# Attention over a head-wise softmax on one core: the Newton steps of four units taken together, and the context in two halves between the score matmuls

## The chip, the cores and the metric

One core of a Trainium2 chip runs the whole layer in one launch. The metric is the device time of that launch in microseconds. The clock of TensorE has two levels, 1.2 and 2.4 GHz; the profile gives the granted clock as a share of the higher one.

## The reference, cut to what matters

The layer is x + attention(layernorm(x)) + ffn(layernorm(x)) on 2048 tokens of 128 values, 16 heads of 8. The unusual part is the softmax: it goes over the axis of the heads, not over the keys.

```python
Q, K, V = proj(Wq, bq), proj(Wk, bk), proj(Wv, bv)   # (1, 16, 2048, 8)
scores = jnp.einsum('bhqd,bhkd->bhqk', Q, K) * scale
attn = jax.nn.softmax(scores, axis=1)                 # over the 16 heads
context = jnp.einsum('bhqk,bhkd->bhqd', attn, V)
return jnp.einsum('bsd,ed->bse', context, Wo) + bo
```

So for each pair of a query and a key there are a maximum over 16 heads, 16 exponentials, their sum z, and 16 products with 1/z. The feed-forward part (a shared expert and eight routed ones) is done before the attention loop and isn't touched.

## The kernel before, in words

**Units.** The attention is cut into units of 128 keys by 128 queries, all 16 heads. A query block has 512 queries (four query tiles), there are 4 blocks (`NB`), and in each block 16 key tiles; that is 256 units (`UNITS`). Unit u belongs to query tile u mod 4 (`QS` is 4). The loop body holds eight units (`BODY`), j is the place in it. Every engine runs its own `step(u0, j, ...)` once for each unit, and the engines meet through semaphores only. Each engine issues its instructions in the order in which they are written.

**One unit, engine by engine.**
- TensorE: `scores` writes the scores of 16 heads into four PSUM banks, four matmuls for each bank. Two of the four banks ("own", groups 0 and 1) alternate between units, the other two (groups 2 and 3) are shared by all units. `shift` subtracts the maximum with four matmuls of 512 columns. `z_sum` adds the last four partial sums of the exponentials into the bank `ps_z`, with four fp32 matmuls. `context` adds the products of probabilities and values into the bank `ps_c` with 16 fp32 matmuls, which the trace shows as 32.
- VectorE: `max_over_heads` (L617, a reduction over 2048 columns), `reciprocal` (two Newton steps on 128 columns, L622 and L625) and `probabilities` (L633, the exponentials times 1/z, 2048 columns).
- ScalarE: three exponentials (L470, L473 for the shared banks, L476 for the own ones), and `rough_reciprocal`, which takes 1/z roughly as exp(-ln z) (L452, L454).
- GpSimd: three additions that reduce 16 heads to four (L385, L388, L393).
- SP: it stages keys (`stage_k`, L276), queries (`stage_q`, L284) and values (`stage_v`, L289). The values of a key tile wait for a context that is four units back (`s_pv`), and whatever is next on the queue waits behind them.

**The order before.** TensorE in step u: shifts of u (they wait for the maximum of u, `s_m`), scores of u+1 into the shared banks (they wait for the exponentials of u), own scores of u+2, normalizer sum of u-1, context of u-2 (both wait for probabilities, `s_p`). VectorE in step u: maximum of u+1 (it waits for its scores, `s_sc`), Newton steps of u-1, probabilities of u-1. The exponentials have four buffers (`EBUF`).

**The bank `ps_z`.** It holds the sum, the first Newton product and the reciprocal of one unit in three of its quarters. TensorE, ScalarE and VectorE all use it, and semaphores keep them from using it at the same time.

**Ends of blocks.** After the last context of a block, ScalarE copies `ps_c` (`context_out`), TensorE projects it (`project`), and VectorE adds it to the result (`finish`). The context that comes next clears the bank first (`opens`).

Of the kernel before, what the change touches and what calls it, by code (L numbers as in the profile page):

```python
# [7 lines left out]
ALU = mybir.AluOpType  # L8
# [22 lines left out]
EBUF = 4  # L31
# [17 lines left out]
def layer_kernel(nc, x_in, w_in, down_in, cols_in, rows_in, out):  # L49
    with ExitStack() as ctx:  # L50
# [35 lines left out]
        q_parts = sb("q_parts_sb", [P, PARTS, S], BF16)  # L86
        k_parts = sb("k_parts_sb", [P, PARTS, S], BF16)
# [21 lines left out]
        r0 = sb("r0", [P, 2, P])  # L109
        ex = sb("ex", [P, EBUF, 2048])  # L110

# [99 lines left out]
        z_sum_of = ps_z[:, 0:P]  # L211
        newton_of = ps_z[:, P:2 * P]
        r_of = ps_z[:, 2 * P:3 * P]
# [188 lines left out]
        def _(act):  # L402
# [45 lines left out]
            def rough_reciprocal(u, par):  # L448

                act.wait_ge(s_z, u + 1)  # L450
                wait(act, s_r, u - 1)
                act.activation(ln_z[:, par, :], z_sum_of, ACT.Ln).then_inc(s_ln, 1)  # L452
                act.wait_ge(s_ln, u + 1)
                act.activation(r0[:, par, :], ln_z[:, par, :], ACT.Exp, scale=-1.0).then_inc(s_rr, 1)  # L454
# [8 lines left out]
            def step(u0, j, qb, pair, first):  # L463
                u = u0 + j
                par = j % 2
                e = ex[:, j % EBUF, :]

                wait(act, s_pv, u - EBUF + 1)
                act.wait_ge(s_sub2, u + 1)
                act.activation(e[:, 1024:1536], bank[bank_of(2, par)], ACT.Exp, scale=SCALE  # L470
                               ).then_inc(s_e2, 1)
                act.wait_ge(s_sub3, u + 1)
                act.activation(e[:, 1536:2048], bank[bank_of(3, par)], ACT.Exp, scale=SCALE  # L473
                               ).then_inc(s_e3, 1)
                act.wait_ge(s_sub01, u + 1)
                act.activation(e[:, 0:1024], own_heads(par), ACT.Exp, scale=SCALE).then_inc(s_e01, 1)  # L476
                if exists(u - 1):
                    rough_reciprocal(u - 1, (j - 1) % 2)
                if first and j == 1 and not (isinstance(qb, int) and qb == 0):
                    context_out(u - 2, qb - 1)  # L480

            blocks(act, step)
            rough_reciprocal(UNITS - 1, 1)
# [4 lines left out]
        def _(dve):  # L488
# [130 lines left out]
            def reciprocal(u, par):  # L619

                dve.wait_ge(s_rr, u + 1)
                dve.scalar_tensor_tensor(newton_of, z_sum_of, -1.0, r0[:, par, :],  # L622
                                         ALU.mult, ALU.mult).then_inc(s_nw, 1)
                dve.wait_ge(s_nw, u + 1)
                dve.scalar_tensor_tensor(r_of, newton_of, 2.0, r0[:, par, :],  # L625
                                         ALU.add, ALU.mult).then_inc(s_r, 1)

            def probabilities(u, j):

                r = r_of.unsqueeze(1).broadcast_to([P, H, P])  # L630
                dve.wait_ge(s_r, u + 1)
                e = ex[:, j % EBUF, :].rearrange("p (h n) -> p h n", n=P)
                dve.tensor_tensor(e, e, r, ALU.mult).then_inc(s_p, 1)  # L633
# [16 lines left out]
            def step(u0, j, qb, pair, first):  # L650
                u = u0 + j
                if exists(u + 1):
                    max_over_heads(u + 1, (j + 1) % 2)
                if exists(u - 1):
                    reciprocal(u - 1, (j - 1) % 2)
                    probabilities(u - 1, j - 1)
                if first and j == 1 and not (isinstance(qb, int) and qb == 0):
                    finish(qb - 1)

            blocks(dve, step)  # L660
            reciprocal(UNITS - 1, 1)
            probabilities(UNITS - 1, UNITS - 1)
# [4 lines left out]
        def _(pe):  # L667
# [132 lines left out]
            def context(u, k, opens, qb, pair):  # L800
# [13 lines left out]
                for i in range(4):  # L814
# [6 lines left out]
                ins.then_inc(s_pv, 1)  # L821

            def z_sum(u, k):
                pe.wait_ge(s_quad, u + 1)
                wait(pe, s_p, u)
                for h in range(4):
                    ins = pe.matmul(z_sum_of, ident[:, :],  # L827
# [21 lines left out]
            def step(u0, j, qb, pair, first):  # L849
                u = u0 + j  # L850
                later = first and not (isinstance(qb, int) and qb == 0)
                shift(u, j)
                if exists(u + 1):
# [16 lines left out]
            for n in (2, 1):  # L870
# [37 lines left out]
```

## Time and profile before

| | |
|---|---|
| three runs | 1433.14, 1438.35, 1439.28 us; median 1438.35 us |
| the profiled execution | 1437.51 us, of it a span of 1435.7 us from the first to the last instruction |
| mean granted clock of TensorE | 0.988 |

In the profile PE is TensorE's matmuls, PEld its weight loads (they overlap the matmuls), DVE is VectorE, ACT ScalarE, POOL GpSimd and SP SyncE; a q behind a name is the engine's sequencer. Times are microseconds where nothing else is said. The first 110 us hold the projections and the feed-forward part, the rest is the loop over 256 units.

### The profile page before, as it was taken

How to read it: one execution, taken by the hardware profiler on the slowest of the kernel's cores; microseconds unless marked ns; L12 is line 12 of the kernel's file. 1: busy time of each engine (PE TensorE's matmuls, PEld its weight loads, DVE VectorE, ACT ScalarE, POOL GpSimd, SP SyncE). 2: the span in 40 equal slices, each digit the busy share in tenths (PEclk: the TensorE clock that was granted, in tenths of full speed). 3: DMA queues.
4: the chain of work that ended last, by engine and by line, in shares of the span. 5: the costliest groups of instructions: out<-in, count | busy, mean ns of one | idle time of the engine just before them, and what ended most of it. 6: DMA issues, size and time to landing. Idle time of an engine off the chain costs nothing.

```text
span 1435.7 us, 38288 instructions
## 1 busy us (share of the span) xinstructions
PE 1222.9 (85%) x15776; PEld 823.0 (57%) x15776; DVE 1336.9 (93%) x1166; ACT 701.0 (49%) x1342; POOL 999.8 (70%) x808
## 2 busy tenths in 40 slices
PE   5998888888888888888888888888888888888886
PEld 3465555555555555555555555555555555555554
DVE  4547999999999999999998999999999999999996
ACT  2524555555555555555554555555554555555553
POOL 3506777777777777777776777777777777777774
PEclk9998999999999999999999999999999999999998
DMA  2410000000011000000011000000011000000000
GB/s 68 88 65 10 33 32 27 25 25 31 31 40 48 32 32 23 24 31 31 25 42 52 26 24 31 31 27 22 29 37 58 29 29 31 31 23 24 31 24 9
DMA packets 32979, 47.75 MB, mean 33 GB/s; under 512 B 14368, under 2 KB 18592, under 8 KB 32928
## 3 DMA queue, kind: packets, MB, share of 16 engines
q1 hardware_dynamic: 32352, 45.95, 9.3%
q10 hardware_dynamic: 576, 1.06, 0.3%
q8 instruction: 40, 0.66, 0.2%
q14 instruction: 11, 0.09, 0.0%
HBM read 26.03 MB, written 4.19 MB: 21 GB/s over the span
## 4 chain that ended last, share of the span: by engine, by line
PE 46%; ACT 24%; DVE 16%; issue 13%; DMA 1%; DVEq 0%; SPq 0%; ACTq 0%
PE context_bank L817 14%; ACT ex L476 13%; PE normalizers L827 13%; DVE mx L617 10%; PE scores L761 8%; ACT ex L470 8%; PE scores L791 5%; DVE ex L633 3%; ACT ex L473 2%; PE scores L743 1%; DVE normalizers L625 1%; PE scores L736 1%; DVE normalizers L622 1%; DMA x_sb<-x 1%; PE context_bank L725 1%
## 5 line engine op out<-in xcount | busy, mean ns | idle before, releaser
L633 DVE TENSOR_TENSOR ex<-ex,normalizers 128x2048 f32<-128x2048 f32 x256 | 585.3, 2286 | 8.8
L617 DVE TENSOR_REDUCE mx<-scores 128x128 bf16<-128x2048 f32 x256 | 584.5, 2283 | 7.9 <-PE scores L761 7.9
L385 POOL TENSOR_TENSOR hid<-ex 128x512 f32<-128x512 f32 x256 | 325.9, 1273 | 362.1 <-ACT ex L473 335.1
L761 PE MATMUL scores<-q_st,k_st 72*128 72x128 bf16 x4096 | 363.0, 222 | 174.7 <-ACT ex L476 139.4
L761 PEld LDWEIGHTS scores<-q_st,k_st 72*128 72x128 bf16 x4096 | 233.0, 98 | 386.3 <-ACT ex L470 137.3
L393 POOL TENSOR_TENSOR hid<-hid 128x512 f32<-128x512 f32 x256 | 326.6, 1276 | 20.1
L388 POOL TENSOR_TENSOR hid<-ex 128x512 f32<-128x512 f32 x256 | 324.3, 1267 | 0.0
L827 PE MATMUL normalizers<-hid,ident 128*128 128x128 f32 x2048 | 288.5, 284 | 5.1 <-DVE ex L633 5.1
L452 ACT ACTIVATE ln_z<-normalizers 128x128 f32<-128x128 f32 x256 | 71.1, 278 | 448.3 <-PE normalizers L827 448.3
L817 PE MATMUL context_bank<-ex,v_st 128*32 128x128 f32 x8192 | 278.4, 277 | 2.7 <-DVE ex L633 2.7
L791 PE MATMUL scores<-mx,neg_ident 128*128 128x512 bf16 x1024 | 267.8, 384 | 6.5 <-issue 3.0
L476 ACT ACTIVATE ex<-scores 128x1024 f32<-128x1024 f32 x256 | 263.8, 1030 | 0.5 <-PE scores L791 0.4
L827 PEld LDWEIGHTS normalizers<-hid,ident 128*128 128x128 f32 x2048 | 250.3, 193 | 6.3 <-issue 6.3
L470 ACT ACTIVATE ex<-scores 128x512 f32<-128x512 f32 x256 | 152.9, 597 | 200.7 <-PE scores L791 200.7
L817 PEld LDWEIGHTS context_bank<-ex,v_st 128*32 128x32 f32 x8192 | 209.1, 110 | 34.9 <-DVE ex L633 3.0
L473 ACT ACTIVATE ex<-scores 128x512 f32<-128x512 f32 x256 | 151.4, 591 | 0.0
L791 PEld LDWEIGHTS scores<-mx,neg_ident 128*128 128x128 bf16 x1024 | 79.7, 98 | 124.5 <-DVE mx L617 55.5
L625 DVE SCALAR_TENSOR_TENSOR normalizers<-normalizers,r 128x128 f32<-128x128 f32 x256 | 76.6, 299 | 8.7
L454 ACT ACTIVATE r<-ln_z 128x128 f32<-128x128 f32 x256 | 79.2, 310 | 8.1
L622 DVE SCALAR_TENSOR_TENSOR normalizers<-normalizers,r 128x128 f32<-128x128 f32 x256 | 74.5, 291 | 8.4 <-ACT r L454 7.9
L441 ACT ACTIVATE xn<-scores 128x512 f32<-128x512 f32 x20 | 11.9, 597 | 39.8 <-PE scores L736 39.8
L598 DVE TENSOR_TENSOR xn<-xn,scores 128x512 f32<-128x512 f32 x16 | 11.0, 688 | 15.7 <-PE scores L743 15.7
(114 smaller groups left out, 271.4 us busy)
## 6 DMA issues: line engine op xcount, KB each, us to landing
k_st<-k_parts SPq DMA_DIRECT2D x64, 288.0 KB
v_st<-v_pad SPq DMA_DIRECT2D x64, 256.0 KB, 2.4
q_st<-q_parts SPq DMA_DIRECT2D x48, 96.0 KB
k_parts<-k_parts_sb SPq DMA_DIRECT2D x12, 128.0 KB, 2.2
q_parts<-q_parts_sb SPq DMA_DIRECT2D x12, 128.0 KB, 2.2
x_sb<-x SPq DMA_DIRECT2D x4, 256.0 KB, 5.9
out<-hid SPq DMA_DIRECT2D x4, 256.0 KB, 2.4
w_sb<-w ACTq DMA_DIRECT2D x1, 640.0 KB, 7.7
```

The lines of the kernel that those rows point to most:

```text
L385: pool.tensor_tensor(sum2[:, j % 2, 0, :], e[:, 1024:1536], e[:, 1536:2048], ALU.add).then_inc(s_pair, 1)
L388: pool.tensor_tensor(sum2[:, j % 2, 1, :], e[:, 0:512], e[:, 512:1024], ALU.add).then_inc(s_pair, 1)
L393: pool.tensor_tensor(sum4[:, j % 2, :], sum2[:, j % 2, 0, :], sum2[:, j % 2, 1, :], ALU.add).then_inc(s_quad, 1)
L470: act.activation(e[:, 1024:1536], bank[bank_of(2, par)], ACT.Exp, scale=SCALE).then_inc(s_e2, 1)
L473: act.activation(e[:, 1536:2048], bank[bank_of(3, par)], ACT.Exp, scale=SCALE).then_inc(s_e3, 1)
L476: act.activation(e[:, 0:1024], own_heads(par), ACT.Exp, scale=SCALE).then_inc(s_e01, 1)
L617: dve.tensor_reduce(mx[:, par, :], all_heads(par), AX.X, ALU.max).then_inc(s_m, 1)
L633: dve.tensor_tensor(e, e, r, ALU.mult).then_inc(s_p, 1)
L761: ins = pe.matmul(dst[:, P * i:P * i + P], k_st[:, (k // QS) % 2, 4 * g + i, :], q_st[:, k % QS, 4 * g + i, :], start=(i == 0), stop=True, ...
L791: return pe.matmul(bank[bank_of(g, par)].rearrange("p (h n) -> p h n", n=P), neg_ident[:, :], m, start=False, stop=True, skip_group_check= ...
L817: ins = pe.matmul(ps_c[32 * jj:32 * jj + 32, P * s:P * s + P], v_st[:, (k // QS) % 2, h, :], ex[:, k % EBUF, P * h:P * h + P], start=False ...
L827: ins = pe.matmul(z_sum_of, ident[:, :], sum4[:, k % 2, P * h:P * h + P], start=(h == 0), stop=(h == 3))
```

## The change

It does two things at once.

1. The bank `ps_z` gets a quarter for each of four successive units (`z_of`). The Newton steps run once per four units, in place, on all 512 columns of the bank (`reciprocals`). The rough reciprocals get four buffers instead of two. VectorE's probabilities come four units after the maximum's step instead of one, so the exponentials get eight buffers (`EBUF = 8`); the room comes from `q_parts` and `k_parts`, which now lie in the upper four of them. VectorE waits in each step for the logarithm of u-1 before it touches the bank, and the normalizer sum waits for the probabilities of u-4.
2. The context comes five units late instead of two and is cut into two halves of eight matmuls. In step u the first half of the context of u-5 stands between the shifts of u and the shared scores of u+1, the second half between those scores and the normalizer sum. The normalizer sum moves ahead of the own scores. Where a block begins (`opens`, now j = 5) the context stays whole, at the end of the step.

```diff
-EBUF = 4
+EBUF = 8
...
-        z_sum_of = ps_z[:, 0:P]
-        newton_of = ps_z[:, P:2 * P]
-        r_of = ps_z[:, 2 * P:3 * P]
+        def z_of(k):
+
+            return ps_z[:, P * (k % QS):P * (k % QS) + P]
...
-            def rough_reciprocal(u, par):
+            def rough_reciprocal(u, k):
 
                 act.wait_ge(s_z, u + 1)
-                wait(act, s_r, u - 1)
-                act.activation(ln_z[:, par, :], z_sum_of, ACT.Ln).then_inc(s_ln, 1)
+                act.activation(ln_z[:, k % 2, :], z_of(k), ACT.Ln).then_inc(s_ln, 1)
                 act.wait_ge(s_ln, u + 1)
-                act.activation(r0[:, par, :], ln_z[:, par, :], ACT.Exp, scale=-1.0).then_inc(s_rr, 1)
+                act.activation(r0[:, k % QS, :], ln_z[:, k % 2, :], ACT.Exp, scale=-1.0).then_inc(s_rr, 1)
...
+            def reciprocals(u):
+
+                dve.wait_ge(s_rr, u + QS)
+                rough = r0[:, :, :].rearrange("p k n -> p (k n)")
+                dve.scalar_tensor_tensor(ps_z[:, :], ps_z[:, :], -1.0, rough, ALU.mult, ALU.mult
+                                         ).then_inc(s_nw, QS)
+                dve.wait_ge(s_nw, u + QS)
+                dve.scalar_tensor_tensor(ps_z[:, :], ps_z[:, :], 2.0, rough, ALU.add, ALU.mult
+                                         ).then_inc(s_r, QS)
+
+            def probabilities(u, k):
+
+                if k % QS == 0:
+                    dve.wait_ge(s_r, u + QS)
+                r = z_of(k).unsqueeze(1).broadcast_to([P, H, P])
+                e = ex[:, k % EBUF, :].rearrange("p (h n) -> p h n", n=P)
                 dve.tensor_tensor(e, e, r, ALU.mult).then_inc(s_p, 1)
...
                 u = u0 + j
                 if exists(u + 1):
                     max_over_heads(u + 1, (j + 1) % 2)
-                if exists(u - 1):
-                    reciprocal(u - 1, (j - 1) % 2)
-                    probabilities(u - 1, j - 1)
-                if first and j == 1 and not (isinstance(qb, int) and qb == 0):
+                if exists(u - QS):
+
+                    dve.wait_ge(s_ln, u)
+                    if j % QS == 0:
+                        reciprocals(u - QS)
+                    probabilities(u - QS, j - QS)
+                if first and j == QS and not (isinstance(qb, int) and qb == 0):
                     finish(qb - 1)
...
-            def context(u, k, opens, qb, pair):
+            def context(u, k, opens, qb, pair, part=None):
 
                 pe.wait_ge(s_p, u + 1)
...
             def z_sum(u, k):
                 pe.wait_ge(s_quad, u + 1)
-                wait(pe, s_p, u)
+                wait(pe, s_p, u - QS + 1)
...
+                opens = first and j == QS + 1
+                past = u - QS - 1
+
+                halves = exists(past) and not opens
                 shift(u, j)
+                if halves:
+                    context(past, j - QS - 1, False, qb, pair, 0)
                 if exists(u + 1):
                     pe.wait_ge(s_e2, u + 1)
                     scores(j + 1, 2)
                     pe.wait_ge(s_e3, u + 1)
                     scores(j + 1, 3).then_inc(s_sc, 1)
-                if later and j == 2:
+                if halves:
+                    context(past, j - QS - 1, False, qb, pair, 1)
+                if later and opens:
                     project(qb - 1)
+                if exists(u - 1):
+                    z_sum(u - 1, j - 1)
                 if exists(u + 2):
                     pe.wait_ge(s_e01, u + 1)
                     own_scores(u0, j, 2, qb, pair)
-                if exists(u - 1):
-                    z_sum(u - 1, j - 1)
-                if exists(u - 2):
-                    context(u - 2, j - 2, first and j == 2, qb, pair)
+                if exists(past) and opens:
+                    context(past, j - QS - 1, True, qb, pair)
```

## Rows read from the trace of the kernel before

**Rows 1.** The page, part 1: busy time, share of the span, instructions.

```profile
PE 1222.9 (85%) x15776; PEld 823.0 (57%) x15776; DVE 1336.9 (93%) x1166; ACT 701.0 (49%) x1342; POOL 999.8 (70%) x808
```

**Rows 2.** Stretches: length, busy by engine (instructions), granted clock, DMA share, GB/s.

```profile
125.00:400.00 275.00, 237.33 (x3252) 160.88 (x3253) 271.31 (x218) 139.80 (x270) 204.65 (x164) 1.00 0.08 28
```

**Rows 3.** Time line of one unit: start, length, engine, line, instruction [idle before].

```profile
697.87 2.29 DVE L633 TENSOR_TENSOR ex<-ex,normalizers 128x2048 f32<-128x2048 f32 x1
...
700.07 2.28 DVE L617 TENSOR_REDUCE mx<-scores 128x128 bf16<-128x2048 f32 x1
...
702.27 0.29 DVE L622 SCALAR_TENSOR_TENSOR normalizers<-normalizers,r 128x128 f32<-128x128 f32 x1
...
702.93 2.29 DVE L633 TENSOR_TENSOR ex<-ex,normalizers 128x2048 f32<-128x2048 f32 x1
...
704.89 0.62 PE L761 MATMUL scores<-q_st,k_st 72*128 72x128 bf16 x8 [0.52 <-ACT ex L476]
705.13 2.28 DVE L617 TENSOR_REDUCE mx<-scores 128x128 bf16<-128x2048 f32 x1
...
705.36 1.13 PE L827 MATMUL normalizers<-hid,ident 128*128 128x128 f32 x8
...
706.42 1.08 PE L817 MATMUL context_bank<-ex,v_st 128*32 128x128 f32 x32
706.53 0.28 ACT L452 ACTIVATE ln_z<-normalizers 128x128 f32<-128x128 f32 x1 [1.69 <-PE normalizers L827]
...
706.84 0.31 ACT L454 ACTIVATE r<-ln_z 128x128 f32<-128x128 f32 x1
...
707.47 0.55 PEld L791 LDWEIGHTS scores<-mx,neg_ident 128*128 128x128 bf16 x4 [0.24 <-DVE mx L617]
```

**Rows 4.** Waits from 600 to 1000 us: total, times, longest.

```profile
PE scores L761 <- ACT ex L476: 42.7, 76, 0.8
...
DVE mx L617 <- PE scores L761: 2.8, 1, 2.8
```

**Rows 5.** The chain that ended last, 700 to 712 us, by line.

```profile
by line: PE normalizers L827 24.2%; PE context_bank L817 20.6%; ACT ex L476 17.3%; PE scores L761 15.5%; ACT ex L470 9.9%; PE scores L791 6.3%; issue 6.2%; ACT ex L473 1.2%
```

**Rows 6.** Line 640: durations in ns (min/median/max), first and last start.

```profile
L640 DVE TENSOR_TENSOR hid<-x_sb,context_bank x4: 687/688/689, 450.8 to 1432.3; 128x512 f32<-128x512 f32 x4
```

**Rows 7.** The end of the loop: time line, then one of the stretches.

```profile
1418.10 1.48 PE L827 MATMUL normalizers<-hid,ident 128*128 128x128 f32 x8 [1.91 <-DVE ex L633]
...
1419.51 1.94 PE L817 MATMUL context_bank<-ex,v_st 128*32 128x128 f32 x32
...
1423.37 1.13 PE L827 MATMUL normalizers<-hid,ident 128*128 128x128 f32 x8 [1.92 <-DVE ex L633]
...
1425.86 2.29 DVE L633 TENSOR_TENSOR ex<-ex,normalizers 128x2048 f32<-128x2048 f32 x1
...
1428.20 1.26 PE L817 MATMUL context_bank<-ex,v_st 128*32 128x128 f32 x32 [2.68 <-DVE ex L633]
...
1418.70:1422.10 3.40, 2.75 (x37) 1.97 (x36) 1.76 (x3) 0.59 (x2) 1.93 (x2) 0.50 0.00 0
```

**Rows 8.** The beginning of the loop: TensorE's time line, then one of the stretches.

```profile
112.03 1.04 PE L791 MATMUL scores<-mx,neg_ident 128*128 128x512 bf16 x4 [0.78 <-DVE x_sb L646]
...
116.38 1.89 PE L791 MATMUL scores<-mx,neg_ident 128*128 128x512 bf16 x4 [1.09 <-DVE mx L617]
...
119.38 1.03 PE L761 MATMUL scores<-q_st,k_st 72*128 72x128 bf16 x8 [0.26 <-ACT ex L476]
120.21 2.02 PE L827 MATMUL normalizers<-hid,ident 128*128 128x128 f32 x8
...
115.00:125.00 10.00, 8.43 (x43) 5.29 (x41) 5.63 (x5) 4.70 (x8) 6.85 (x6) 0.50 0.00 1
```

**Rows 9.** SP's time line at a change of block, then one of the stretches.

```profile
432.52 0.76 SPq L276 DMA_DIRECT2D k_st<-k_parts  x1
...
440.00:442.00 2.00, 2.00 (x40) 1.88 (x42) 2.00 (x2) 0.42 (x2) 1.92 (x3) 1.00 0.04 16
```

More of the change, by code:

```diff
@@ L85, in layer_kernel @@
         ln_t = sb("ln_t", [P, 6, TT])
-        q_parts = sb("q_parts_sb", [P, PARTS, S], BF16)
-        k_parts = sb("k_parts_sb", [P, PARTS, S], BF16)
         rt = sb("rt", [P, 11, TT, E])
@@ L108, in layer_kernel @@
         ln_z = sb("ln_z", [P, 2, P])
-        r0 = sb("r0", [P, 2, P])
+        r0 = sb("r0", [P, QS, P])
         ex = sb("ex", [P, EBUF, 2048])
+        parts_room = ex[:, 4:8, :].bitcast(BF16).rearrange("p b n -> p (b n)")
+        q_parts = parts_room[:, 0:PARTS * S].rearrange("p (i n) -> p i n", i=PARTS)
+        k_parts = parts_room[:, PARTS * S:2 * PARTS * S].rearrange("p (i n) -> p i n", i=PARTS)
         kf, qf, rest = ex[:, 0, :], ex[:, 1, :], ex[:, 2:4, :]
@@ L477, in step @@
                 if exists(u - 1):
-                    rough_reciprocal(u - 1, (j - 1) % 2)
-                if first and j == 1 and not (isinstance(qb, int) and qb == 0):
-                    context_out(u - 2, qb - 1)
+                    rough_reciprocal(u - 1, j - 1)
+                if first and j == QS and not (isinstance(qb, int) and qb == 0):
+                    context_out(u - 1 - QS, qb - 1)
             blocks(act, step)
-            rough_reciprocal(UNITS - 1, 1)
+            rough_reciprocal(UNITS - 1, UNITS - 1)
             context_out(UNITS - 1, NB - 1)
@@ L617, in max_over_heads @@
                 dve.tensor_reduce(mx[:, par, :], all_heads(par), AX.X, ALU.max).then_inc(s_m, 1)
[L619 to L632, printed above, removed]
+            def reciprocals(u):
[11 more added lines that the diff above has]
+                e = ex[:, k % EBUF, :].rearrange("p (h n) -> p h n", n=P)
                 dve.tensor_tensor(e, e, r, ALU.mult).then_inc(s_p, 1)
@@ L653, in step @@
                     max_over_heads(u + 1, (j + 1) % 2)
-                if exists(u - 1):
-                    reciprocal(u - 1, (j - 1) % 2)
-                    probabilities(u - 1, j - 1)
-                if first and j == 1 and not (isinstance(qb, int) and qb == 0):
+                if exists(u - QS):
[3 more added lines that the diff above has]
+                    probabilities(u - QS, j - QS)
+                if first and j == QS and not (isinstance(qb, int) and qb == 0):
                     finish(qb - 1)
             blocks(dve, step)
-            reciprocal(UNITS - 1, 1)
-            probabilities(UNITS - 1, UNITS - 1)
+            reciprocals(UNITS - QS)
+            for u in range(UNITS - QS, UNITS):
+                probabilities(u, u)
             finish(NB - 1)
@@ L813, in context @@
                 s = k % QS
-                for i in range(4):
+                for i in range(4) if part is None else range(2 * part, 2 * part + 2):
                     for jj in range(4):
@@ L820, in context @@
                                         start=False, stop=True, skip_group_check=True)
-                ins.then_inc(s_pv, 1)
+                if part != 0:
+                    ins.then_inc(s_pv, 1)
             def z_sum(u, k):
                 pe.wait_ge(s_quad, u + 1)
-                wait(pe, s_p, u)
+                wait(pe, s_p, u - QS + 1)
                 for h in range(4):
-                    ins = pe.matmul(z_sum_of, ident[:, :],
+                    ins = pe.matmul(z_of(k), ident[:, :],
                                     sum4[:, k % 2, P * h:P * h + P], start=(h == 0), stop=(h == 3))
@@ L862, in step @@
                     own_scores(u0, j, 2, qb, pair)
-                if exists(u - 1):
-                    z_sum(u - 1, j - 1)
-                if exists(u - 2):
-                    context(u - 2, j - 2, first and j == 2, qb, pair)
+                if exists(past) and opens:
+                    context(past, j - QS - 1, True, qb, pair)
             blocks(pe, step)
             z_sum(UNITS - 1, BODY - 1)
-            for n in (2, 1):
+            for n in range(QS + 1, 0, -1):
                 context(UNITS - n, BODY - n, False, NB - 1, PAIRS - 1)
```

## The prediction

> **What bounds the kernel now.** I read the shares of the page first. VectorE is busy 1336.9 of the 1435.7 us, TensorE 1222.9 [rows 1]; two engines are near full, so a share alone decides nothing. The table by stretches comes next: from 125 us on VectorE is busy 271.31 of 275.00 us, and the stage is one loop of 256 equal units [rows 2]. The time line of one unit shows how it turns [rows 3]: on VectorE the maximum over heads starts at 700.07, the first Newton step at 702.27, the multiplication by the reciprocal at 702.93, the next maximum at 705.13. The period is 5.06 us, and no instruction starts more than 0.1 us from the end of the one before it. VectorE is full. Over 78 units its maxima waited only 2.8 us for scores, once [rows 4]. TensorE has one wait in each unit, 42.7 us over 76 times, for the exponentials that free the score banks [rows 4]. The chain of waits still runs mostly through TensorE and ScalarE [rows 5]: that chain is as long as VectorE's (the 0.24 us that its weight load waits for the maximum [rows 3] is all it has to spare), so a shorter VectorE alone would win little until TensorE's order changes too.
>
> **The order of the waits in the new code.** This decides the case, and it is read from the diff. VectorE in step u-1 does the maximum of unit u, then the multiplication of unit u-5. TensorE in step u waits for the maximum of u, does the four shifts, and then takes the first half of the context of u-5, which waits for the multiplication of u-5. That is the instruction that VectorE only begins when the maximum of u is done. Behind this wait in TensorE's order stand the shared scores of unit u+1, and VectorE's next instruction, the maximum of u+1, needs them. So the two engines take turns: multiplication, half a context, eight score matmuls, maximum, multiplication. Before, the context and the normalizer sums stand behind the scores of u+1, so that their wait for VectorE holds up nothing that VectorE needs next.
>
> **The price of the turn, at full clock.** From the end of a multiplication: 0.05 us until a context matmul starts (1425.86 plus 2.29 against 1428.20) [rows 7]; half a context, 0.53 us, as a whole one takes 1.05 us from 706.42 to the start of the shifts at 707.47 [rows 3]; eight score matmuls, 0.62 us as at 704.89 [rows 3]; and a handover back to VectorE, which I put at 0.04 us, an estimate from the one just named. Sum 1.24 us. Now the maximum starts 0.09 us before the nominal end of the multiplication (697.87 plus 2.29 against 700.07) [rows 3]. Each turn costs 1.33 us more. It happens in steps 5 to 254, which are 250, less four (5, 69, 133, 197) where the context is left whole and behind the scores: 246 turns, 327 us.
>
> **The Newton steps.** Removed: two instructions a unit, which with their gaps take 0.66 us (702.27 to 702.93) [rows 3], 256 times, 169 us. Added: two on 512 columns for every four units. No such instruction is in the trace. The lower bound is the form of 128 columns, 0.29 us, the upper one four of them, 1.20 us. I take 0.69 us, from the sum of a 512-column PSUM operand with one from SBUF [rows 6], plus a gap of 0.04 us (half of 0.66, less the 0.29 that one takes): 64 x 2 x 0.73 = 93 us. Net -76 us; the bounds shift it by -51 and +65 us. These steps lie on the path before and after.
>
> **What gets cover.** The new wait of VectorE for the logarithm of u-1: counted from the end of the multiplication, the scores have been issued by 1.05, the second half of the context by 1.58, the normalizer sum (1.13 us) ends at 2.7, the logarithm at 3.0 and the rough reciprocal at 3.35 [rows 3], while the maximum ends at 1.24 + 2.28 = 3.5. It costs nothing, with 0.2 us in hand before a Newton step and 0.5 elsewhere. The own scores move behind the normalizer sum; they are issued by 3.2, also before the maximum's end. The exponentials of u run beside the multiplication. Buffers: eight for the exponentials, read five units later, so ScalarE's wait for them is over long before. On SP's queue the values of a key tile wait for a context that now comes three steps later, and the next tile's keys are queued behind it; they then have a little over two periods, some 13 us, where after the transfer issued at 432.52 the DMA engines were down to a share of 0.04 from 440 us on [rows 9]. At a change of query block the queries are queued too; up to 5 us for each of three changes goes into the range. Block ends: the last result and the projection keep their places relative to each other, nothing changes beyond 2 us. Start and end: the first units have no multiplication, so VectorE idles for about 8 us, against some 4 us of waits now, and at the end the multiplications run on without the alternation whose gaps of 1.9 us TensorE's rows show [rows 7]; together +2 us, an estimate.
>
> Sum at full clock: 1435.7 + 327 - 76 + 2 = 1689 us of span, a period of 5.73 us and 0.36 us of Newton steps per unit.
>
> **TensorE's clock.** The new turn leaves TensorE idle in each unit: from the end of the shifts, 1.1 us after the maximum, to the end of the multiplication, 2.25 us after it; with the Newton steps, every fourth unit, to 3.7 us. That is 1.2 and 2.6 us. What such gaps do is in the trace. Around gaps of 0.78 and 1.09 us, before 112.03 and 116.38, the granted clock fell to 0.50, which is 1.2 GHz, and stayed there for 10 us although TensorE was busy 8.43 of them [rows 8]. At the end it fell to 0.50 after a gap of 1.91 us and was back at 2.4 GHz for the normalizer sum at 1423.37, 1.13 us long [rows 7]; the next gap of 1.92 us it survived. In the loop, with one gap of 0.52 us per unit [rows 3], it stays at 1.00 [rows 2]. The Trainium skill (TensorE: Matmul & The Clock Gate, section "Why this matters for your kernels") warns only of idle gaps longer than any of these; by it the clock would stay up, and that is the first rival below. The fall between 110 and 116 us speaks against relying on that rule.
>
> At 1.2 GHz a turn reads: 0.05; half a context 0.97 (1.94 a whole one, 1419.51 [rows 7]); scores 1.03; 0.04: the maximum starts at 2.09 instead of 1.24. Then the logarithm comes late as well: scores issued by 1.85 (0.83 from 119.38 to 120.21), second half by 2.82, normalizer sum 2.02 [rows 8], logarithm done at 5.16, where the maximum ended at 4.37. The multiplication ends at 7.49, so a turn costs 1.76 us more than at full clock, and about 0.35 us more before a Newton step. In all 246 turns that is 433 + 22 us: 2144 us. I take two units in five: gaps of over 1 us brought the clock down in two places of three, each time for one or two units, and a unit at the low clock leaves few gaps, so it climbs again. That adds 182 us: 1871 us of span, and with the 1.8 us around the span in the profiled execution (1437.5, which lies 0.8 us under the median of the three runs, 1438.35) some 1870 us.
>
> **Rivals.**
> - The clock stays at 2.4 GHz. For it: gaps shorter than 2 us survived once, and the matmuls from half a context to the own scores are dense. Against: 110 to 116 us. It gives 1690 us.
> - The clock stays at 1.2 GHz nearly throughout. For it: the 10 us from 115 to 125 us, dense and still low. Against: it came back both times. 2100 to 2150 us.
> - Not slower: TensorE's first half never waits, because the multiplication it needs is a unit older than I read. Then half a context takes the place of a wait for the exponentials of about its size (42.7 us over 76 [rows 4]), the Newton saving is free, and the 76 us come off: 1362 us. It decides if VectorE can finish the multiplication of u-5 before the maximum of u; the diff queues it after. Nothing in the profile speaks for it beyond the gap's being there.
> - The Newton steps of 512 columns cost four of 128: 65 us on top, 1935 us. It changes the size, not the sign.
>
> **How the numbers follow.** Turn with a clock that falls part of the time: 0.60, 1870 us, from 1720 to 2010 (one unit in ten to three in four). Full clock: 0.26, 1690. Low throughout: 0.08. Not slower: 0.04, and 0.02 for costs and gains that cancel within 0.5%, which is about what a measurement of this kernel can tell from no change. The range that leaves out the low clock throughout and the faster case is 1675 to 2010. Faster 0.04, same 0.02, slower 0.94.
>
> **What would show it.** In the changed profile: VectorE's maximum waits for the score matmuls in nearly every unit, 1.2 to 2.1 us each, 300 us or more in total, where 78 units now hold one such wait of 2.8 us [rows 4]; the first context matmuls of each unit, or their weight load, wait for the multiplication; VectorE's share falls from 93% to 70% or so; a Newton instruction takes near 0.69 us, and there are 128 of them; the table by stretches shows a granted clock of 0.8 or so in the loop, and wherever it is 1.00 four units take 24.4 us. Wrong would be: a maximum that follows its predecessor at once, or context matmuls that begin while the multiplication before them still has 2 us to run.

## The result, and the profile after

The changed kernel takes 1814.35 us (median of four runs, 1812.33 to 1818.72) against 1438.57 us: 1.2627 times the time before, with a 95% interval of 1.2588 to 1.2665. It is slower by 376 us. The profiled execution took 1818.72 us, of it a span of 1816.9 us.

The page's parts 1 and 2, which answer to [rows 1] (granted clock in tenths of 2.4 GHz):

```profile
PE 1349.3 (74%) x15776; PEld 919.0 (51%) x15776; DVE 1305.7 (72%) x782; ACT 701.3 (39%) x1342; POOL 997.1 (55%) x808
...
PEclk9898899889889988988888898899899898898988
```

VectorE is busy for 31 us less than before, and its share falls from 93% to 72%: it now stands still for over 500 us. The page's part 5 says for whom (group, count, busy, mean ns, idle before it and who ended that):

```profile
L620 DVE TENSOR_REDUCE mx<-scores 128x128 bf16<-128x2048 f32 x256 | 586.7, 2292 | 371.4 <-PE scores L770 371.4
...
L826 PE MATMUL context_bank<-ex,v_st 128*32 128x128 f32 x8192 | 372.6, 307 | 374.4 <-DVE ex L638 374.0
L638 DVE TENSOR_TENSOR ex<-ex,normalizers 128x2048 f32<-128x2048 f32 x256 | 584.0, 2282 | 59.2 <-ACT ln_z L455 57.0
...
L626 DVE SCALAR_TENSOR_TENSOR normalizers<-normalizers,r 128x512 f32<-128x512 f32 x64 | 44.8, 700 | 11.7 <-ACT r L457 4.4
L629 DVE SCALAR_TENSOR_TENSOR normalizers<-normalizers,r 128x512 f32<-128x512 f32 x64 | 44.8, 700 | 6.7
```

Two waits face each other: the maximum waits 371.4 us for score matmuls, in 252 of its 256 instances, and the context waits 374.0 us for the multiplication. That is the taking of turns. That the two sums are nearly the same is no part of this reading: in a plain turn the waits are 1.29 and 1.15 us, beside the Newton steps 2.22 and 2.99 us. Where before the chain lay mostly on TensorE and ScalarE [rows 5], it now passes from hand to hand (page, part 4):

```profile
DVE ex L638 32%; DVE mx L620 22%; PE context_bank L826 13%; PE scores L770 9%; PE normalizers L837 7%; DVE normalizers L629 3%; DVE normalizers L626 3%; PE scores L752 1%; ACT ln_z L455 1%; PE scores L745 1%; PE context_bank L734 0%; PE normalizers L734 0%; DMA x_sb<-x 0%; PE scores L688 0%; PE scores L800 0%
```

The time line shows a fourth unit with its Newton steps, then a plain one (compare [rows 3]):

```profile
900.00 2.29 DVE L620 TENSOR_REDUCE mx<-scores 128x128 bf16<-128x2048 f32 x1 [1.29 <-PE scores L770]
...
902.41 0.70 DVE L626 SCALAR_TENSOR_TENSOR normalizers<-normalizers,r 128x512 f32<-128x512 f32 x1
...
903.95 2.29 DVE L638 TENSOR_TENSOR ex<-ex,normalizers 128x2048 f32<-128x2048 f32 x1
...
906.37 1.08 PE L826 MATMUL context_bank<-ex,v_st 128*32 128x128 f32 x16 [2.99 <-DVE ex L638]
...
907.38 1.03 PE L770 MATMUL scores<-q_st,k_st 72*128 72x128 bf16 x8
...
908.45 2.29 DVE L620 TENSOR_REDUCE mx<-scores 128x128 bf16<-128x2048 f32 x1 [2.22 <-PE scores L770]
...
911.78 2.29 DVE L638 TENSOR_TENSOR ex<-ex,normalizers 128x2048 f32<-128x2048 f32 x1 [1.04 <-ACT ln_z L455]
...
915.36 2.29 DVE L620 TENSOR_REDUCE mx<-scores 128x128 bf16<-128x2048 f32 x1 [1.29 <-PE scores L770]
...
917.57 2.28 DVE L638 TENSOR_TENSOR ex<-ex,normalizers 128x2048 f32<-128x2048 f32 x1
...
919.90 0.64 PE L826 MATMUL context_bank<-ex,v_st 128*32 128x128 f32 x16 [1.15 <-DVE ex L638]
...
920.48 0.62 PE L770 MATMUL scores<-q_st,k_st 72*128 72x128 bf16 x8
...
921.13 2.29 DVE L620 TENSOR_REDUCE mx<-scores 128x128 bf16<-128x2048 f32 x1 [1.29 <-PE scores L770]
```

From 915.36 to 921.13 is a turn at full clock: 5.77 us (forecast 5.73), with a wait of 1.29 us before the maximum. The first six rows are the other kind: TensorE stands still for 2.99 us beside the Newton steps, and then half a context takes 1.08 us instead of 0.64 and eight score matmuls 1.03 instead of 0.62. The table by stretches gives the clock of just these parts:

```profile
902.00:906.00 4.00, 1.10 (x6) 0.31 (x4) 3.74 (x4) 2.28 (x4) 2.15 (x3) 0.98 0.29 98
906.00:912.50 6.50, 6.13 (x57) 4.78 (x58) 3.24 (x3) 0.59 (x2) 1.76 (x2) 0.50 0.05 19
912.50:926.00 13.50, 9.93 (x136) 6.44 (x138) 10.54 (x5) 7.18 (x13) 8.39 (x7) 0.99 0.00 0
```

The gap, then 6.5 us at 1.2 GHz, then 13.5 us at 2.4 GHz although the plain units in it have gaps of 0.71 to 1.16 us. Between 200 and 1300 us the mean granted clock is 0.89, so some 22% of the loop's time is at the lower level.

### The profile page after: what moved, and what is told of

Read it like the earlier page. It is cut to its first block, busy times and chain, and to the rows that moved or that the text cites. A ratio compares the mean times of both kernels' runs of the same rounds, so it can differ in the third digit from the quotient of the medians.

```text
span 1816.9 us, 38120 instructions
## 1 busy us (share of the span) xinstructions
PE 1349.3 (74%) x15776; PEld 919.0 (51%) x15776; DVE 1305.7 (72%) x782; ACT 701.3 (39%) x1342; POOL 997.1 (55%) x808
## 4 chain that ended last, share of the span: by engine, by line
DVE 60%; PE 34%; issue 3%; ACT 2%; DMA 0%; DVEq 0%; SPq 0%
DVE ex L638 32%; DVE mx L620 22%; PE context_bank L826 13%; PE scores L770 9%; PE normalizers L837 7%; DVE normalizers L629 3%; DVE normalizers L626 3%; PE scores L752 1%; ACT ln_z L455 1%; PE scores L745 1%; PE context_bank L734 0%; PE normalizers L734 0%; DMA x_sb<-x 0%; PE scores L688 0%; PE scores L800 0%
## 5 line engine op out<-in xcount | busy, mean ns | idle before, releaser
L620 DVE TENSOR_REDUCE mx<-scores 128x128 bf16<-128x2048 f32 x256 | 586.7, 2292 | 371.4 <-PE scores L770 371.4
L826 PE MATMUL context_bank<-ex,v_st 128*32 128x128 f32 x8192 | 372.6, 307 | 374.4 <-DVE ex L638 374.0
L826 PEld LDWEIGHTS context_bank<-ex,v_st 128*32 128x32 f32 x8192 | 215.5, 118 | 533.9 <-DVE ex L638 397.9
L770 PE MATMUL scores<-q_st,k_st 72*128 72x128 bf16 x4096 | 358.4, 237 | 2.2 <-ACT ex L479 0.5
L837 PE MATMUL normalizers<-hid,ident 128*128 128x128 f32 x2048 | 349.0, 322 | 8.0 <-DVE ex L638 8.0
L837 PEld LDWEIGHTS normalizers<-hid,ident 128*128 128x128 f32 x2048 | 295.2, 222 | 68.5 <-issue 66.9
L800 PE MATMUL scores<-mx,neg_ident 128*128 128x512 bf16 x1024 | 280.6, 399 | 59.4 <-DVE mx L620 56.0
L770 PEld LDWEIGHTS scores<-q_st,k_st 72*128 72x128 bf16 x4096 | 287.4, 107 | 71.5 <-issue 57.9
L800 PEld LDWEIGHTS scores<-mx,neg_ident 128*128 128x128 bf16 x1024 | 88.2, 104 | 162.6 <-DVE mx L620 88.8
L626 DVE SCALAR_TENSOR_TENSOR normalizers<-normalizers,r 128x512 f32<-128x512 f32 x64 | 44.8, 700 | 11.7 <-ACT r L457 4.4
L629 DVE SCALAR_TENSOR_TENSOR normalizers<-normalizers,r 128x512 f32<-128x512 f32 x64 | 44.8, 700 | 6.7
L752 PE MATMUL scores<-xnT,w_sb 128*128 128x512 f32 x40 | 24.0, 684 | 0.0
```

The lines of the kernel that those rows point to most:

```text
L620: dve.tensor_reduce(mx[:, par, :], all_heads(par), AX.X, ALU.max).then_inc(s_m, 1)
L770: ins = pe.matmul(dst[:, P * i:P * i + P], k_st[:, (k // QS) % 2, 4 * g + i, :], q_st[:, k % QS, 4 * g + i, :], start=(i == 0), stop=True, ...
L800: return pe.matmul(bank[bank_of(g, par)].rearrange("p (h n) -> p h n", n=P), neg_ident[:, :], m, start=False, stop=True, skip_group_check= ...
L837: ins = pe.matmul(z_of(k), ident[:, :], sum4[:, k % 2, P * h:P * h + P], start=(h == 0), stop=(h == 3))
```

## Experiments

The theory is the forecast's: the first half of the context, placed ahead of the shared scores, waits for a multiplication that VectorE begins only after the maximum, so that the engines take turns; the gaps this leaves bring TensorE's clock down. The first rival is that the late, grouped Newton steps with their new waits are what costs. Each experiment was compared with runs of the kernel before on the same chip (1433.9 to 1439.6 us); where no interval is given, the time is that of one profiled execution.

### The place of the first half

**Behind the scores.** Both halves together behind the shared scores, all else as in the changed kernel:

```diff
                 shift(u, j)
-                if halves:
-                    context(past, j - QS - 1, False, qb, pair, 0)
...
                 if halves:
-                    context(past, j - QS - 1, False, qb, pair, 1)
+                    context(past, j - QS - 1, False, qb, pair)
```

> The changed kernel with the first half of the context put back behind the shared scores, next to the second half; context still five units late, Newton steps still on 512 columns. Theory (taking turns: the half context in front of the scores waits for a multiplication that VectorE only begins when the maximum is done, and the next maximum waits behind it): VectorE's maxima stop waiting for scores, the 371 us of that wait in the changed kernel go, and the time falls to 1400 to 1480 us; TensorE's own order (context, normalizer sum, own scores, all behind the multiplication) may then be the bound, at 4.9 to 5.3 us a unit. Rival (the late, grouped Newton steps with their new waits for logarithm and reciprocal are what costs): still about 1800 us, since they stay.

Measured: 1582.24 us. The maximum's wait for scores fell from 371.4 to 26.0 us and the time by 232 us, so the rival falls. But the time stayed 100 us above my range. What took the place of the removed wait is in the page of this kernel (part 5):

```profile
L638 DVE TENSOR_TENSOR ex<-ex,normalizers 128x2048 f32<-128x2048 f32 x256 | 585.3, 2287 | 134.0 <-ACT ln_z L455 127.7
...
L626 DVE SCALAR_TENSOR_TENSOR normalizers<-normalizers,r 128x512 f32<-128x512 f32 x64 | 44.8, 700 | 54.9 <-ACT r L457 54.9
```

Context and normalizer sum both stand behind the multiplication, so the logarithm comes late: 127.7 and 54.9 us of waits, where the changed kernel has 57.0 and 4.4.

**Whole context ahead.** The opposite dose:

```diff
                 if halves:
-                    context(past, j - QS - 1, False, qb, pair, 0)
+                    context(past, j - QS - 1, False, qb, pair)
...
-                if halves:
-                    context(past, j - QS - 1, False, qb, pair, 1)
```

> The changed kernel with the whole context in front of the scores, nothing behind them. Theory: the turn grows by half a context, 0.53 us at 2.4 GHz and 0.97 us at 1.2 GHz, over 246 turns; at the shares of the clock in the changed kernel that is 130 to 160 us, less what the normalizer sum gains by having no half in front of it (57 us of waits for the logarithm are there to be won): 1890 to 1970 us. Rival (the place of the context doesn't matter): 1815 us.

Measured: 1891.2 us. A plain turn takes 6.21 us (910.41 to 916.62), 0.44 more than with half a context ahead:

```profile
910.41 2.29 DVE L620 TENSOR_REDUCE mx<-scores 128x128 bf16<-128x2048 f32 x1 [1.73 <-PE scores L770]
912.62 2.28 DVE L638 TENSOR_TENSOR ex<-ex,normalizers 128x2048 f32<-128x2048 f32 x1
916.62 2.29 DVE L620 TENSOR_REDUCE mx<-scores 128x128 bf16<-128x2048 f32 x1 [1.73 <-PE scores L770]
```

The wait before the maximum grows with the piece ahead, 1.29 to 1.73 us, and the wait for the logarithm falls from 57.0 to 2.9 us, as the normalizer sum now comes sooner. None, half and whole ahead: 1582, 1814, 1891 us.

**One unit later.** The halves stay where they are, but the context is six units late, so that the multiplication it needs is done before the maximum that lets the shifts begin:

```diff
-                opens = first and j == QS + 1
-                past = u - QS - 1
+                opens = first and j == QS + 2
+                past = u - QS - 2
...
-                    context(past, j - QS - 1, False, qb, pair, 0)
+                    context(past, j - QS - 2, False, qb, pair, 0)
```

(the second half, the whole context at a block's start and the ends of blocks on ScalarE and VectorE move along by one unit)

> The changed kernel with the context six units late instead of five, the halves where they are; the multiplication that the first half needs is then done before the maximum that lets the shifts begin. Theory: no turn, VectorE full again: 4.77 us a unit (4.41 for maximum and multiplication, 0.36 for a fourth of two Newton steps), 1362 us if the clock stays up, up to 1450 us if TensorE's gap beside the Newton steps brings it down. Rival (grouped Newton steps and their waits): about 1800 us. A second rival (half a context in front of the scores delays them by its own 0.53 us whatever it waits for): 1815 less 246 x 0.7, about 1640 us.

Measured: 1477.77 us, 337 us off the changed kernel by one unit of distance. That is the cause, with every instruction kept and the order within a unit left in place; what moves beside it are the ends of blocks, three in the whole loop. It also rules out the second rival: half a context ahead of the scores is nearly free when what it waits for is done. But the time is above my range, and the reason is a wait that I had named and costed at nothing (the page's part 5, and the waits of 700 to 1000 us: total, times, longest):

```profile
L770 PE MATMUL scores<-q_st,k_st 72*128 72x128 bf16 x4096 | 326.6, 224 | 49.1 <-DMA k_st<-k_parts 36.8
...
PE scores L770 <- DMA k_st<-k_parts: 12.2, 7, 7.8
```

On SP's queue the keys of a tile stand behind the values of the tile before, which wait for the context. Each unit of lateness of the context pushes the keys back; at six units they land too late. At five units this isn't so: there the score matmuls wait 0.4 us for keys in the whole changed kernel, and 2.4 us with both halves behind the scores.

### Each part alone

**The halves without the grouped Newton steps.** The kernel before, context of u-2 in two halves:

```diff
                 shift(u, j)
+                if halves:
+                    context(u - 2, j - 2, False, qb, pair, 0)
...
+                if halves:
+                    context(u - 2, j - 2, False, qb, pair, 1)
...
-                if exists(u - 2):
+                if exists(u - 2) and opens:
```

> The kernel before with only the context cut in halves: the context of u-2 (its old distance), first half between the shifts and the shared scores, second half behind them; Newton steps still once a unit on 128 columns, normalizer sum where it was. Theory (taking turns): the half again waits for a multiplication that VectorE begins after the maximum, and here the normalizer sum of u-1, both Newton steps and the multiplication are all in the ring: 6.75 us a unit at 2.4 GHz (half context, scores, second half, own scores, normalizer sum, logarithm and exponential, two Newton steps, multiplication), 9.1 us at 1.2 GHz; with gaps of 2 us in each unit both occur, 1860 to 2450 us. Rival (the grouped Newton steps make the changed kernel slow): 1435 to 1450 us, as before.

Measured: 2384.85 us, granted clock 0.716. The chain of waits of one unit, in order of time, is the ring that I had listed, here at 1.2 GHz:

```profile
908.24 1.01 PE context_bank L817 x16
909.25 0.97 PE scores L761 x8
910.22 1.83 PE normalizers L828 x8
...
912.07 0.29 ACT ln_z L452
...
912.38 0.32 ACT r L454
...
912.72 0.31 DVE normalizers L622
...
913.05 0.31 DVE normalizers L625
...
913.39 2.30 DVE ex L633
...
915.73 1.08 PE context_bank L817 x16
916.81 0.97 PE scores L761 x8
917.77 0.35 PE context_bank L817
```

It takes 9.53 us (908.24 to 917.77), where I had 9.1. The maximum is not in it: it runs beside the second half, the own scores and the sum.

**The grouped Newton steps without the halves.** The changed kernel with TensorE's steps in the order of before:

```diff
-                if exists(u - 1):
-                    z_sum(u - 1, j - 1)
                 if exists(u + 2):
                     pe.wait_ge(s_e01, u + 1)
                     own_scores(u0, j, 2, qb, pair)
-                if exists(past) and opens:
-                    context(past, j - QS - 1, True, qb, pair)
+                if exists(u - 1):
+                    z_sum(u - 1, j - 1)
+                if exists(past):
+                    context(past, j - QS - 1, opens, qb, pair)
```

(and both calls of the halves removed)

> The changed kernel with TensorE's steps in the order of before: shifts, shared scores, own scores, normalizer sum, whole context; so the grouped Newton steps and the late context alone. Theory (the place of the first half makes the change slow, and a gap beside the grouped Newton steps costs some clock): TensorE-bound at 5.07 us in three units of four, 5.9 us in the fourth, where normalizer sum and context wait out the Newton steps: 1490 us at 2.4 GHz, up to 1560 us with the clock falling in that gap. The 76 us saved on VectorE don't show. Rival (the grouping is to blame): about 1800 us.

Measured: 1536.9 us, 101 us slower than before. So the grouped steps, too, lose in this order: VectorE's 76 us don't show because TensorE's chain is as long [rows 5], and the normalizer sum and the context wait behind the grouped steps. The granted clock is 0.957 here against 0.986 in the profiled execution before, so a part of the 101 us may be clock; that wasn't tested apart. The halves alone cost 949 us, both together 376 us: the late, grouped normalizer takes the logarithm and three quarters of the Newton steps out of the halves' ring, which would explain why the combination is better than the halves by themselves. That last step is read from the order of the code and wasn't tested.

### The clock

**All gaps filled, and only the long ones.** Matmuls that add zero to the context bank, ahead of the first half; first four in a plain unit and ten in a fourth unit, then the ten alone:

```diff
                 shift(u, j)
+                if halves:
+                    for _ in range(10 if j % QS == 1 else 4):
+                        pe.matmul(ps_c[:, :], zeros[:, :], neg_ident[:, :].unsqueeze(1).broadcast_to(
+                            [P, 4, P]), start=False, stop=True, skip_group_check=True)
```

> The changed kernel with matmuls that add zero to the context bank (512 columns, bfloat16) in TensorE's idle time ahead of the waiting first half: four in each unit, ten in each fourth unit, where the Newton steps make the gap longer. They do no work of the layer. Theory: the granted clock stays at 1.00 in the loop and the time is that of my sum at full clock, 1690 us (5.77 us a turn, 1.5 us of Newton steps every four units). Rival (the low clock is only a sign of the stall and costs nothing): 1815 us or more, whatever the clock shows.

> The changed kernel with the ten zero-adding matmuls in each fourth unit only, none in the plain units, whose gap of 1.15 us ahead of the first half stays. Theory, revised after the traces: the clock falls after the 3 us gap beside the grouped Newton steps alone, so this is enough: granted clock 0.98 or more and 1716 to 1730 us, as with all gaps filled. Rival (my prediction's view that the gaps of over 1 us in plain units bring it down too): a clock near 0.93 and 1750 us or more.

Measured: 1715.85 us with all gaps filled, 1721.46 us with the long ones only. The stretch from 200 to 1300 us, first of the changed kernel, then with all gaps filled, then with the long ones filled:

```profile
200.00:1300.00 1100.00, 816.24 (x9978) 560.61 (x9977) 810.18 (x417) 431.26 (x832) 624.89 (x499) 0.89 0.07 24
```
```profile
200.00:1300.00 1100.00, 975.90 (x11579) 613.48 (x11581) 859.55 (x445) 459.28 (x887) 665.67 (x531) 1.00 0.07 26
```
```profile
200.00:1300.00 1100.00, 863.41 (x11022) 562.69 (x11020) 857.16 (x443) 456.91 (x882) 664.06 (x530) 1.00 0.07 26
```

The low clock costs 99 us, and useless work on TensorE buys them back. The two profiled executions lie 103 us apart, and 91 of these show in two waits of VectorE: the one for scores falls from 371.4 to 334.3 us, the one for the logarithm from 57.0 to 2.6 us. The gaps of 1.15 us in plain units, left open in the third kernel, don't bring the clock down; the gap of 3 us does. Gaps between the two lengths went either way. Once in each filled kernel the shifts come late by themselves; the first line is from the kernel with all gaps filled, where the clock stayed at 1.00, the second from the one with the long gaps filled, where it was near 0.5 from 900 to 911 us:

```profile
899.38 1.03 PE L800 MATMUL scores<-mx,neg_ident 128*128 128x512 bf16 x4 [2.23 <-issue]
```
```profile
900.70 1.89 PE L800 MATMUL scores<-mx,neg_ident 128*128 128x512 bf16 x4 [2.27 <-issue]
```

The Trainium skill (TensorE: Matmul & The Clock Gate, section "Why this matters for your kernels") warns of gaps of about 3 us between bursts; in this loop the trace agrees on the gaps of 2.9 to 3.0 us and of 1.15 us, while the fall after the gap of 2.27 us, and the one at the start of the loop with gaps of 0.78 and 1.09 us [rows 8], don't fit it.

**The same where the context is behind the scores.**

```diff
+                if halves and j % QS == 1:
+                    for _ in range(8):
+                        pe.matmul(ps_c[:, :], zeros[:, :], neg_ident[:, :].unsqueeze(1).broadcast_to(
+                            [P, 4, P]), start=False, stop=True, skip_group_check=True)
                 if halves:
                     context(past, j - QS - 1, False, qb, pair)
```

> The kernel with the whole context behind the shared scores, five units late, with eight matmuls that add zero where it waits out the grouped Newton steps, in each fourth unit. Theory: of its 144 us over the kernel before a good part is the low clock that follows this gap (two waits of VectorE of over 2 us in each four units); with the clock up four units take 3 x 4.75 + 6.9 = 21.1 us instead of 23.3: 1440 to 1490 us. Rival (the waits for logarithm and reciprocal are all the order's, not the clock's): 1582 us.

Measured: 1512.86 us. Of the 148 us by which this order exceeds the kernel before in its own comparison (1582.24 against 1433.94), 69 to 75 were the clock (69 between the two times, 75 when each is taken against its own comparison, here 1439.59). The rest, 73 us, stays at a clock of 1.00: the wait for the logarithm is 71.5 us and that for the rough reciprocal 54.5 us, more together than the rest, as VectorE also has less work than before. So both the theory and its rival held a part, and my range for it was too low.

### Versions that beat both

**Keys ahead.** The context six units late, and SP stages the values of a tile after the keys of the next one, with the same semaphore values:

```diff
-                    wait(sp, s_pv, u - QS)
-                    stage_v(kt, i2)
+                    if i2 == 1:
+                        late_v(2 * pair, 0, u - 2 * QS)
+                    elif not isinstance(pair, int):
+                        late_v(2 * pair - 1, 1, u - 2 * QS)
...
                 two_tiles(qb, 0, True)
+                two_tiles(qb, 1, False)
                 store(qb - 1)
```

> The kernel with the context six units late, and SP's queue put in another order: the keys of a tile are staged before the values of the tile before it, so that they no longer stand behind the values' wait for a context that now comes late; the block's output store moves one pair of tiles later. Theory: the 37 us that score matmuls waited for keys go, and what hangs on them: 1400 to 1440 us. What stays is the low clock after the grouped Newton steps. Rival (the keys' wait is hidden): 1478 us as with the old queue order.

Measured: 1419.85 us, 0.9875 times the kernel before (0.984 to 0.9911), 58 us less than with the old order of the queue. The score matmuls no longer wait for keys, and the maximum's wait for scores falls from 91.1 to 31.3 us. The output store moved too, by one pair of key tiles; it wasn't tested apart.

**Keys ahead and filled.** The same with five zero-adding matmuls ahead of the normalizer sum in each fourth unit:

```diff
+                if halves and j % QS == 1 and not (first and j == QS + 1):
+                    for _ in range(5):
+                        pe.matmul(ps_c[:, :], zeros[:, :], neg_ident[:, :].unsqueeze(1).broadcast_to(
+                            [P, 4, P]), start=False, stop=True, skip_group_check=True)
                 if exists(u - 1):
                     z_sum(u - 1, j - 1)
```

> The kernel with keys ahead and, in each fourth unit, five matmuls that add zero ahead of the normalizer sum that waits out the grouped Newton steps. Theory: no gap there, the granted clock stays at 1.00, four units take 19.0 to 19.8 us where they take 20.3 in the kernel before: 1365 to 1405 us, faster than before by 2 to 5%. Rival (the time after the Newton steps is lost to something else than the clock): the same time as with keys ahead alone, whatever the clock shows.

Measured: 1408.22 us, 0.9789 times (0.9753 to 0.9826), the fastest version, and 3 us above the upper end of my range. The filling gave 12 us; with keys ahead the clock was already at 0.98 in the loop, so there was little to win. Four units take 19.80 us:

```profile
908.09 2.29 DVE L631 TENSOR_REDUCE mx<-scores 128x128 bf16<-128x2048 f32 x1
910.30 2.28 DVE L649 TENSOR_TENSOR ex<-ex,normalizers 128x2048 f32<-128x2048 f32 x1
912.64 2.29 DVE L631 TENSOR_REDUCE mx<-scores 128x128 bf16<-128x2048 f32 x1
...
932.44 2.29 DVE L631 TENSOR_REDUCE mx<-scores 128x128 bf16<-128x2048 f32 x1
```

A plain unit is 4.55 us, and VectorE's own instructions would allow 4.41: the maximum starts 0.13 us after the multiplication would let it, when the eighth score matmul is done.

**A quarter instead of a half.**

```diff
                 if exists(u + 1):
                     pe.wait_ge(s_e2, u + 1)
                     scores(j + 1, 2)
+                if halves:
+                    context(past, j - QS - 2, False, qb, pair, 0)
+                if exists(u + 1):
                     pe.wait_ge(s_e3, u + 1)
...
-                for i in range(4) if part is None else range(2 * part, 2 * part + 2):
+                for i in range(4) if part is None else ((0,), (1, 2, 3))[part]:
```

> The filled kernel with keys ahead, and with the context split one to three instead of two to two: only a quarter of it (0.26 us) ahead, and placed between the two groups of shared scores, where TensorE waits for the second exponential. In the filled kernel a plain unit takes 4.55 us, because all eight score matmuls start only after the half context and the second exponential (907.43) and the maximum starts 0.13 us late. Theory: with only four of them behind the second exponential, the unit falls to VectorE's own 4.41 us, four units to some 19.3 us, and the time by 64 x 0.4 to 0.5 us: 1375 to 1385 us. Rival (what binds is elsewhere, in VectorE's own sequence): 1408 us as before.

Measured: 1425.11 us, 0.9899 times (0.9868 to 0.993), slower than the halves by 17 us. The forecast missed. The scores' time line shows the first reason:

```profile
901.16 0.40 PE L781 MATMUL scores<-q_st,k_st 72*128 72x128 bf16 x4
...
901.49 0.43 PE L837 MATMUL context_bank<-ex,v_st 128*32 128x128 f32 x8
...
901.85 0.40 PE L781 MATMUL scores<-q_st,k_st 72*128 72x128 bf16 x4
...
904.91 0.70 DVE L637 SCALAR_TENSOR_TENSOR normalizers<-normalizers,r 128x512 f32<-128x512 f32 x1 [0.34 <-ACT r L468]
```

The second exponential was done at 901.59, but the quarter kept TensorE until 901.85, so the scores ended where they ended before (4.55 us a unit again). And three quarters behind the scores push the normalizer sum back, so that the Newton steps wait 0.34 us. They start 2.63 us after the maximum instead of 2.41, which over 64 groups is 14 of the 17 us. Both reasons are read from the trace and weren't tested apart.

## Why the prediction was right, and where it was off

- **The order of the waits: right.** The forecast rested on this one reading of the diff. The two facing waits, the one before 252 of 256 maxima, and above all the 337 us that one unit of distance gives back show it.
- **The price of a turn: right.** 5.77 us against 5.73. The wait in VectorE is 1.29 us where I had a handover, half a context, scores and a handover adding to 1.24.
- **The Newton steps: right in size, short in gaps.** An instruction on 512 columns takes 0.700 us (I took 0.69). But a group adds 1.74 us to a unit, where I had 1.46: in the kernel with all gaps filled the multiplication starts 3.95 us after the maximum, against 2.21 in a plain unit. With 0.04 us a turn this is 28 us more; the span measured at full clock is 1714 us instead of 1689.

```profile
902.44 2.29 DVE L620 TENSOR_REDUCE mx<-scores 128x128 bf16<-128x2048 f32 x1 [2.88 <-PE scores L770]
...
906.39 2.29 DVE L638 TENSOR_TENSOR ex<-ex,normalizers 128x2048 f32<-128x2048 f32 x1
```

- **The clock: right in mechanism, too large in share.** This is the step that was mis-sized: "two units in five", 182 us. Measured by filling: 99 us, of 455 us for a loop that is low throughout, or 22%. I took it that gaps of over 1 us bring the clock down; in the loop the gaps of 1.15 us don't and the gap of 3 us does, once in four units, and the low spell then lasts about one unit. This error of 83 us too much and the 25 us too little of the step above partly cancel, and leave about 1814 of my 1870. The ends of the range don't follow from the sum either: one unit in ten gives 1736 us and three in four 2032, where I wrote 1720 and 2010; the measured time lies in both.

  The trace of the kernel before had the case, in the one place where a maximum waited 2.8 us for scores [rows 4]. I used the gaps at the two ends of the loop instead. In the dense loop one gap of 2.99 us was followed by the low clock for about 7 us (TensorE's time line, then a stretch):

```profile
766.50 1.66 PE L791 MATMUL scores<-mx,neg_ident 128*128 128x512 bf16 x4 [2.99 <-issue]
...
768.00:770.00 2.00, 1.66 (x16) 1.40 (x15) 0.94 (x1) 1.04 (x2) 1.77 (x2) 0.50 0.00 0
```

- **The logarithm: right.** It costs nothing at full clock (2.6 us of waits in the filled kernel) and 57.0 us in the changed kernel, nearly all behind a fallen clock (1.04 us at 911.78).
- **SP's queue: right for the change, but with less room than it seemed.** The changed kernel's page shows no wait for keys; one unit later they cost 58 us.
- **The rivals.** Full clock (1690): it is what the filled kernel shows, 1716. Low throughout: not in the changed kernel; the halves alone come near it (0.716). Not slower, 1362 us: fell; even with the turn removed and the clock up, 1408 us is what is left. Four units then take 19.80 us, not the 19.1 of my sum: in three of them the scores end 0.13 us late, and the Newton steps of the fourth add 1.74 us, not 1.46.

## What to carry to other kernels

Before moving a waiting instruction forward on an in-order engine, write down what it waits for, when that is begun on the other engine, and what stands behind it here: if the other engine's next instruction needs one of those, the two engines take turns and their times add. One more unit of distance, where the buffers have room for it, can remove the whole loss, but then look at every queue that waits for the same semaphore, the DMA queue too. An engine relieved of work shows no gain while another chain is as long, and its waits can cost the other engine clock.

## What was not expected of the hardware

- With only the long gaps filled, gaps of 1.15 us in three units of four left the mean granted clock at 1.00 from 200 to 1300 us; one gap of 2.9 to 3.0 us in four units was followed by 6.5 us at 1.2 GHz in the stretch shown. A gap of 2.23 us left the clock up once, one of 2.27 us in another run did not.
- Matmuls that add zero, issued into the gap, held the mean granted clock at 1.00 in the loop and made the kernel 99 us faster.
- The price of a pair of dependent VectorE instructions on 512 columns is 1.54 us from the start of the first to the start of what follows (902.41 to 903.95), 0.14 us more than their busy time.
